# Two pairs of PSUM banks for Y, earlier statistics loads and written-out loops in a convolution and wavelet-mixing kernel

**Profile.** One profiled execution on the slowest core, in us unless ns is written; L12 is line 12 of the kernel. 1 busy time (PEld: TensorE's weight loads), 2 busy tenths in 40 slices (PEclk: granted clock), 3 DMA queues, 4 the chain that ended last, 5 costly groups with the idle time before them and its releaser, 6 DMA issues.

```text
span 3842.2 us, 145916 instructions
## 1 busy us (share of the span) xinstructions
PE 3447.6 (90%) x59253; PEld 3041.3 (79%) x59253; DVE 2638.3 (69%) x4421; ACT 2057.7 (54%) x3740; POOL 1578.0 (41%) x1420
## 2 busy tenths in 40 slices
PE   2899998989989899989999989999898988989988
PEld 2788787878878788777887778878787787878877
DVE  4776767767677676766757677676775767767676
ACT  1563645646365463655636556464664636646365
POOL 2543534344343443435425354353433434444343
PEclk8999999999999999999999999999999999999999
DMA  5133230322314123131332313323032230422314
GB/s 128 31 79 87 67 79 23 96 68 67 89 30 98 50 68 98 46 87 35 77 89 55 82 31 78 88 67 79 24 93 71 68 84 21 100 61 67 93 33 94
DMA packets 330290, 266.90 MB, mean 69 GB/s; under 512 B 266016, under 2 KB 297648, under 8 KB 329648
## 3 DMA queue, kind: packets, MB, share of 16 engines
q1 hardware_dynamic: 329648, 257.69, 27.6%
HBM read 122.62 MB, written 51.38 MB: 45 GB/s over the span
## 4 chain that ended last, share of the span: by engine, by line
issue 32%; PE 27%; POOL 21%; SPq 10%; DVE 4%; ACT 3%; DMA 2%; POOLq 1%; DVEq 0%; ACTq 0%
POOL R L1208 12%; PE PS L382 10%; PE PS L388 6%; POOL TL L1227 4%; SPq L284 4%; POOL RP L1218 3%; PE PS L497 3%; SPq L276 3%; PE PS L520 2%; DMA xc<-in_x 1%; PE PS L492 1%; SPq L298 1%; PE PS L483 1%; SPq L258 1%; ACT zr L720 1%
## 5 line engine op out<-in xcount | busy, mean ns | idle before, releaser
L1208 POOL TENSOR_TENSOR R<-zr,R 128x672 f16<-128x672 f32 x416 | 607.9, 1461 | 654.9 <-DVE R L1000 654.9
L829 DVE TENSOR_TENSOR Y<-PS,Y 128x256 f32 (+3 forms) x896 | 457.2, 552 | 203.4 <-ACT Y L728 202.2
L382 PE MATMUL PS<-w,xs 128*128 128x192 f16 (+2 forms) x6750 | 502.2, 234 | 99.4 <-DVE bank_sum L982 80.4
L382 PEld LDWEIGHTS PS<-w,xs 128*128 128x128 f16 x6750 | 483.0, 100 | 106.5 <-DVE bank_sum L982 85.0
L720 ACT ACTIVATE zr<-PS,b1s 128x448 f32<-128x448 f32 (+1 forms) x896 | 436.7, 540 | 205.6 <-POOL R L1208 175.5
L1212 POOL TENSOR_TENSOR xring<-xc,xring 128x896 f16<-128x896 f32 x112 | 205.7, 1837 | 828.1 <-ACT xring L751 828.1
L440 PE MATMUL PS<-zr,m1w 64*128 64x336 f16 x5376 | 464.6, 304 | 19.7 <-ACT zr L720 17.8
L993 DVE SCALAR_TENSOR_TENSOR zr<-PS,scol,zr 128x672 f16<-128x672 f32 x448 | 407.5, 913 | 98.2 <-ACT zr L712 94.3
L695 ACT CAST x<-PS 112x512 f32 (+1 forms) x224 | 131.3, 586 | 641.2 <-PE PS L388 641.2
L454 PEld LDWEIGHTS PS<-m2w,R 128*64 128x64 f16 x10752 | 224.0, 112 | 292.8 <-issue 201.5
L742 ACT CAST I<-PS 112x896 f16<-112x896 f32 x256 | 231.9, 906 | 381.4 <-PE PS L497 381.3
(11 more groups left out here) (133 smaller groups left out, 7905.2 us busy)
## 6 DMA issues: line engine op xcount, KB each, us to landing
xc<-in_x SPq DMA_DIRECT2D x448, 224.0 KB, 3.6
xs<-xring SPq DMA_DIRECT2D x476, 114.0 KB, 3.3
out<-O SPq DMA_DIRECT2D x256, 196.0 KB, 2.6
xp<-xring SPq DMA_DIRECT2D x476, 57.0 KB, 2.5
zr<-in_cw SPq DMA_DIRECT2D x17, 864.0 KB, 4.4
Y<-in_x SPq DMA_DIRECT2D x14, 224.0 KB, 5.8
cw_last<-in_cw SPq DMA_DIRECT2D x1, 288.0 KB, 3.0
xc<-in_m1raw SPq DMA_DIRECT2D x1, 256.0 KB, 2.8
```

The source lines that it names most:

```text
L382: mm(PS[:, 6 + slot, lo * C:(hi + 1) * C], xsw[:, bass.ds((kk * ROWS + row) * WP + dx, LW)], w16[:, w0:w0 + (hi - lo + 1) * C], start=(row ...
L829: return v.tensor_tensor(o, a, b_, op)
L1208: v.tensor_tensor(bands(slot, 1), rt[:, :, :, :], bands(slot, 0), ALU.subtract).then_inc(S["r_lo"], 1)
```

**Timings so far.**

| | before |
|---|---|
| median of 3 runs | 3830.45 us (3824.07 to 3834.17) |
| profiled execution, its own time | 3844.03 us |
| its span | 3842.2 us |
| TensorE matmul busy | 3447.6 us (90%) |
| VectorE busy | 2638.3 us (69%) |
| ScalarE busy | 2057.7 us (54%) |
| GpSimd busy | 1578.0 us (41%) |
| mean granted TensorE clock | 0.992 |

**Computes.**

```python
def _L0_conv_ref(x, conv_w, att_w1, att_w2):
    pooled = jnp.mean(x, axis=(2, 3))
    aw = jax.nn.softmax(jax.nn.relu(pooled @ att_w1.T) @ att_w2.T, axis=1)
    out = conv3x3(x, conv_w)                       # 4 experts, padding 1
    return jnp.einsum('bkohw,bk->bohw', out, aw)

def _svt(x, w1, w2, b1, b2):
    yl, yh = _dtcwt_fwd(x)                         # 13- and 19-tap filters by rows and columns, 6 complex bands
    ...
    r1 = relu(mult(xr, w1[0]) - mult(xi, w1[1]) + b1[0])
    i1 = relu(mult(xr, w1[1]) + mult(xi, w1[0]) + b1[1])
    r2 = mult(r1, w2[0]) - mult(i1, w2[1]) + b2[0]
    i2 = mult(r1, w2[1]) + mult(i1, w2[0]) + b2[1]
    return _dtcwt_inv(yl, yh2)

x = x + _L0_conv_ref(_gn(x), ...)
x = x + _svt(_gn(x), ...)
```

**Modification.** From the fourth group (number 3) Y goes to banks 4 and 7 for even groups and to 5 and 6 for odd ones, and `mix2` waits for the drain of the group two before. Bank 5 also holds small results of the next image's statistics, so VectorE reads them after the second of the first four mixing steps, no longer after the fourth, and TensorE waits for that read before group 3 writes Y. The first two chunk loads of the image after next are issued before the last store of an image. The inner loops of ScalarE, VectorE and GpSimd are written out.

```diff
-        Y_BANKS, Y_LAST = (4, 7), (5, 6)
+        Y_BANKS, Y_FIRST = ((4, 7), (5, 6)), 3
+        def y_banks(g):
+            return Y_BANKS[g % 2 if g >= Y_FIRST else 0]
-        def pairs(eng, first, last, body, unroll=2, skip=0):
-            with eng.Fori(skip, (last - first) // unroll) as t:
+        def pairs(first, last, body, unroll=2, skip=0):
+            for t in range(skip, (last - first) // unroll):
                 for o in range(unroll):
                     body(t * unroll + (first + o), o, t)
...
+            def first_loads_of(n, nn):
+                for q in range(2):
+                    sp.wait_ge(S["chunk_lo"], nn * NCH - 1 + q)
+                    sp.nop(nofuse=True)
+                    load_chunk(n, q)
             def measure_loads(n, nn):
-                for q in range(NCH + 2):
-                    if q >= 2:
-                        sp.wait_ge(S["bst_done"], nn * 2 * NCH + 2 * (q - 1))
-                    else:
-                        sp.wait_ge(S["chunk_lo"], nn * NCH - 1 + q)
+                for q in range(2, NCH + 2):
+                    sp.wait_ge(S["bst_done"], nn * 2 * NCH + 2 * (q - 1))
+                    sp.nop(nofuse=True)
                     load_chunk(n, q)
...
                 for e in range(1, NE):
+                    if p == 1 and e == NE - 1:
+                        first_loads_of(later, nn + 1)
                     store(e)
...
+            first_loads_of(1, 1)
             sp.wait_ge(S["bias_lo"], 1)
...
-            def mix2(u, p, g, slot, reuse, banks=Y_BANKS):
+            def mix2(u, p, g, slot):
+                banks = y_banks(g)
                 pe.wait_ge(S["r_hi"], u * NG + g + 1)
-                if reuse:
-                    pe.wait_ge(S["y_hi"], u * NG + g)
-                    pe.wait_ge(S["y_lo"], u * NG + g)
+                if g != 0 and g != Y_FIRST:
+                    used = g - 1 if g < Y_FIRST else g - 2
+                    pe.wait_ge(S["y_hi"], u * NG + used + 1)
+                    pe.wait_ge(S["y_lo"], u * NG + used + 1)
...
                 def step(g, o, t):
                     row_step(u, g, g)
                     mix1(u, p, g - 1, (o + 1) % 2, True)
-                    mix2(u, p, g - 2, o, True)
+                    if g - 2 == Y_FIRST:
+                        small_read()
+                    mix2(u, p, g - 2, o)
...
                 for o in range(4):
-                    step(2 + o, o, 0, o > 0)
-                between()
-                pairs(dve, 2, NG, step, unroll=4, skip=1)
+                    step(2 + o, o, 0, y_banks(o), o > 0)
+                    if o == 1:
+                        between()
+                pairs(2, NG, step, unroll=4, skip=1)
```

More of the change, by code:

```diff
@@ L288, in load_experts, with store_and_split @@
                 sp.dma_start(cw, A["cw"][:, 0:(NEXP - 1) * TAPS]).then_inc(cw_in, 16)
-            def store_and_split(n, u, p, after, nn):
+            def store_and_split(n, u, p, after, later, nn):
                 if p == 1:
@@ L344, in _ @@
             with sp.Fori(0, B) as b:
-                nxt = (b + 1) % B
+                nxt, later = (b + 1) % B, (b + 2) % B
                 measure_loads(nxt, b + 1)
                 for p in range(UNITS):
-                    store_and_split(b, b * UNITS + p, p, nxt, b + 1)
+                    store_and_split(b, b * UNITS + p, p, nxt, later, b + 1)
             for s in range(2):
+                sp.wait_ge(xc_in[s], (B * NCH + 1) * 32)
                 sp.wait_ge(xs_in[s], (B + 1) * 128 * XS_CHUNKS[s])
@@ L533, in shift_sums, with mixing @@
                 i.then_inc(S["shift_sums"], 1)
-            def mixing(u, p, sums, early, between):
+            def mixing(u, p, sums, early, between, small_read):
                 if p == 0:
@@ L545, in mixing @@
                 early()
-                mix2(u, p, 0, 0, False)
+                mix2(u, p, 0, 0)
                 row_step(u, 3, 3)
                 mix1(u, p, 2, 0, True)
-                mix2(u, p, 1, 1, True)
+                mix2(u, p, 1, 1)
                 between()
@@ L562, in mixing @@
                 rows_low(u, 0)
-                mix2(u, p, NG - 2, 0, True)
-                mix2(u, p, NG - 1, 1, False, Y_LAST)
+                mix2(u, p, NG - 2, 0)
+                mix2(u, p, NG - 1, 1)
                 rows_low(u, 1)
@@ L674, in next_moments @@
                     group_moments(b + 1)
-                mixing(u0, 0, lambda: shift_sums(b), scale_row, next_moments)
+                mixing(u0, 0, lambda: shift_sums(b), scale_row, next_moments,
+                       lambda: pe.wait_ge(S["a_chain"], (b + 1) * A_LINKS + A_MOMENTS + 1))
                 inverse(u0, 0, lambda: None,
                         lambda: pe.wait_ge(S["a_chain"], (b + 1) * A_LINKS + A_MOMENTS + 1))
-                mixing(u1, 1, lambda: None, lambda: None, lambda: attention_hidden(b + 1))
+                mixing(u1, 1, lambda: None, lambda: None, lambda: attention_hidden(b + 1),
+                       lambda: pe.wait_ge(S["a_chain"], (b + 1) * A_LINKS + A_HIDDEN))
                 inverse(u1, 1, lambda: attention_logits(b + 1),
@@ L723, in r_full, with y_hi @@
                 ins.then_inc(S["r_full"], 1)
-            def y_hi(u, g, banks=Y_BANKS):
+            def y_hi(u, g, banks):
                 act.wait_ge(S["m2_done"], u * NG + g + 1)
@@ L759, in mixing, with step @@
                 r_full(u, p, 0, False)
-                def step(g, o, t, first=False):
+                def step(g, o, t, banks=None, first=False):
                     z_hi(u, p, g, o % 2)
                     r_full(u, p, g - 1)
-                    y_hi(u, g - 2)
+                    y_hi(u, g - 2, banks or Y_BANKS[o % 2])
                     if first:
@@ L769, in mixing @@
                 for o in range(4):
-                    step(2 + o, o, 0, o == 0)
-                pairs(act, 2, NG, step, unroll=4, skip=1)
+                    step(2 + o, o, 0, y_banks(o), o == 0)
+                pairs(2, NG, step, unroll=4, skip=1)
                 r_full(u, p, NG - 1)
-                y_hi(u, NG - 2)
-                y_hi(u, NG - 1, Y_LAST)
+                y_hi(u, NG - 2, y_banks(NG - 2))
+                y_hi(u, NG - 1, y_banks(NG - 1))
                 if p == 0:
@@ L810, in _ @@
                 conv(b, 1, 1, False)
-                pairs(act, 2, NCONV - 2, lambda kk, o, t: conv(b, kk, o, True))
+                pairs(2, NCONV - 2, lambda kk, o, t: conv(b, kk, o, True))
                 conv(b, NCONV - 2, 0, True)
@@ L1000, in r_hi, with y_lo @@
                 v.tensor_copy(bands(slot, 0), rt[:, :, :, :]).then_inc(S["r_hi"], 1)
-            def y_lo(u, g, banks=Y_BANKS):
+            def y_lo(u, g, banks):
                 dve.wait_ge(S["y2_hi"], u * NG + g + 1)
@@ L1042, in mixing, with step @@
                 r_hi(u, 0, 0, False)
-                def step(g, o, t, reuse=True):
+                def step(g, o, t, banks=None, reuse=True):
                     z_lo(u, p, g, o % 2)
@@ L1048, in step @@
                     r_hi(u, g - 1, (o + 1) % 2, reuse)
-                    y_lo(u, g - 2)
+                    y_lo(u, g - 2, banks or Y_BANKS[o % 2])
                     if o == 1:
@@ L1058, in mixing @@
                 tt(bands(1, 1), rt[:, :, :, :], bands(1, 0), ALU.subtract).then_inc(S["r_lo"], 1)
-                y_lo(u, NG - 2)
-                y_lo(u, NG - 1, Y_LAST)
+                y_lo(u, NG - 2, y_banks(NG - 2))
+                y_lo(u, NG - 1, y_banks(NG - 1))
                 if p == 0:
@@ L1137, in bank @@
                     measure(nn, kk, o // 2, o % 2, t + 1)
-                pairs(dve, 0, NCONV - 2, bank, unroll=4)
+                pairs(0, NCONV - 2, bank, unroll=4)
                 conv(b, NCONV - 2, 0)
@@ L1254, in mixing @@
                 after()
-                pairs(pool, 2, NG, step, unroll=4, skip=1)
+                pairs(2, NG, step, unroll=4, skip=1)
             v.memset(xs[:, 0, :], 0.0)
@@ L1278, in _ @@
                 conv(b, 1, 1)
-                pairs(pool, 2, NCONV, lambda kk, o, t: conv(b, kk, o))
+                pairs(2, NCONV, lambda kk, o, t: conv(b, kk, o))
                 power("pow1", "g_chain", b * G_LINKS + G_POW, gcol[:, 3, :], gcol[:, 2, :],
```

**Forecast.** TensorE was taken to bound both places of the change, losing time to waits for VectorE. From 3830 us, 45 us (banks), 35 us (loads, 15 images) and 8 us (first image) were taken off: about 3742 us, range 3700 to 3788 us.

**Outcome.** Run time went down by 1.0%.

The changed kernel takes 3788.41 us (median of 4 runs, 3787.7 to 3791.74) against 3828.66 us before (median of 4, 3824.07 to 3834.17): ratio 0.9896, 95% interval 0.9879 to 0.9913. That is about 40 us faster, less than half of the 88 us that were forecast, and 0.4 us above the forecast range.

The account below looks back on a forecast made before the run.

Parts of the forecast that it names:

- 45 us from the second pair of banks: TensorE's wait before the second mixing product: each group shrinks about 0.18 us, over perhaps 250 groups.
- 43 us from the earlier loads: Waits for late statistics chunks: 2 to 3 us in each of 15 images, 35 us, and perhaps 8 us in the first.
- nothing from the written-out loops: Inner loops of ScalarE, VectorE and GpSimd: they sit on engines with slack, so given no gain.
- the loop through the rectified values: Mixing: ScalarE fills the single buffer, VectorE rounds, GpSimd takes the remainder; 3.23 us a turn, the limit for a group.
- the sentence on the other side: Strongest case for slower: straight code brings instruction waits, moved statistics hold VectorE up; near 3850 us; slower has chance 0.03.
- The price on the other side: Loss set against the gains in the case for slower: 3 us for each of 32 units, ending near 3850 us.
- Its other half: Case for slower: straight code three times as long makes ScalarE and VectorE wait for instructions; no separate size given.

**Why the prediction was wrong in size.**

**The main cause.** Forecast were 45 us from the second pair of banks, 43 us from the earlier loads and nothing from the written-out loops; the whole change gave 40 us. The earlier loads by themselves gave 17.6 us. The rest lies in the mixing stages, where the banks and the loops take the same wait away. With the loads in place and hardware loops, the second pair, with the statistics moved forward for it, gave 11 us (ratio 0.9954 to 0.9925), and writing the loops out then gave another 11 us (0.9925 to 0.9896): 39.8 us in all. The loops are the stronger of the two. On one pair of banks they alone gave 36.8 us (0.9954 to 0.9858), and the second pair with the moved statistics then took 14.6 us away again (0.9858 to 0.9896). So the main cause of the gain in the mixing is a part that the forecast gave nothing, and the 48 us that are missing are 34 us too many for the banks and 25 us too many for the loads, less the 11 us that the loops brought. Without that part the kernel took 3802.41 us; that the measured time misses the range by only 0.4 us is luck.

**Two pairs of banks were to give 45 us: 0.18 us in each of some 250 groups, until the loop through the rectified values holds the group.** This step failed, in its count and not in its limit. With two pairs and hardware loops four steady groups take 3.25 us each on average, against 3.41 us before, and one turn of the loop is 3.24 us, where 3.23 us were read. But 250 groups are those of both units of an image, and only the second units got shorter, by 1.0 us each and 16.1 us together; the first units together took 0.2 us longer. GpSimd paces their first groups, and the moved statistics took there what the later groups gained (the next paragraph has the numbers). With written-out loops the wait for Y had already shrunk from 0.33 to below 0.1 us: the steady groups take 3.18 us on one pair and 3.18 us on two, and a second pair with the statistics read a step later ended at 0.9863, beside 0.9858 for one pair: no difference.

**That the moved statistics may hold VectorE up stood only in the sentence on the other side.** It belonged in the sum, which put it at nothing. Read after the second mixing step, four small operations hold VectorE for 1.23 us just where GpSimd paces the first unit of an image: TensorE idles 1.47 us once per image, and in the whole change the first units gained only 0.2 us each. Read one step later, with nothing else changed, the kernel took 3777.8 us, 12.6 us less by the ratios, and the mixing stages of the first units together were 8.4 us shorter in the trace. So nearly all that the second pair lost is the place of these four operations. The price on the other side, 3 us in each of 32 units, was far too high beside these 12.6 us, and with it the sum is 3838 us (3742 and 96), not the 3850 us given. Its other half, that straight code makes ScalarE and VectorE wait for instructions, could at most be the one stop of VectorE per image that came with it, 6 us in all.

**"The written-out loops sit on engines that have slack, and I give them nothing."** This step failed too. ScalarE, VectorE and GpSimd are idle 45, 30 and 58% of the span in the profile after, but they stand in chains that TensorE waits for, and in a chain counts how soon each starts after its release, the end of the work that it waits for. With hardware loops ScalarE's copy of Y started 0.97 us after TensorE's last matmuls of it began and VectorE's subtraction 0.78 us after that; with written-out loops it was 0.88 and 0.62 us. In the other chain, the one through the rectified values, VectorE's rounding started 0.12 us after the end of ScalarE's fill with hardware loops and 0.04 us with written-out ones, and one turn fell from 3.24 to 3.15 us; GpSimd started 0.08 us after the rounding in both. A hundred nanoseconds per link do not show in busy shares, and the row that hid them named only "VectorE, Y". In the trace of before, a register instruction of 0.10 us on VectorE, which waits for the copy's semaphore, stands between the end of ScalarE's copy and the start of the subtraction, and none when the loops are written out; the program has some 3,300 instructions fewer for the same work (146,131 and 142,803 with the same banks' order and early loads). That the register work behind the wait is the delay is what the rows suggest; no run took it away by itself. The Trainium skill has a rule that fits, in "Perfetto Trace Analysis" under "Per-engine timelines": an instruction of VectorE or ScalarE is decoded and then waits in a queue, while one that the sequencer handles alone waits for its semaphores at the sequencer. By it a register instruction that carries the wait keeps the next instruction undecoded until the release; the gaps of 0.19 and 0.03 us between the end of ScalarE's copy and VectorE's start (1433.44 to 1433.63, 1406.35 to 1406.38) agree.

**The loads were to give 35 us in 15 images and 8 us in the first.** This step failed in size: alone they gave 17.6 us. The first image gave 12 us, more than forecast; the other fifteen share some 5.6 us. Two things were misread. The profiled execution of before was 3844.03 us, 15 us above the median, and the long chunk waits that were read there belong in part to it: with the loads alone put back late in the changed kernel, the convolutions sum to 884.9 us in the trace, 16 us less than the 900.9 us of before. And the loads moved little: the sync engine issues them behind four ring copies of the last chunk, so VectorE still idled 54.7 us for chunks against 84.6 us before. Whether issuing them ahead of those copies gives more was not tried.

**What to carry to other kernels.**

When an engine that is half idle stands in a chain that the bottleneck waits for, measure the time from each release to the start of what was released, not the engine's busy share; here the gaps were 0.03 and 0.04 us with written-out loops and 0.19 and 0.12 us with hardware loops. Before a second buffer is added to remove a wait, look at what the next limit is (here 3.18 us a group on one pair of banks and on two), in how many of the stages it holds, and at what has to move to make room for the buffer. Parts of a change that shorten the same wait do not add up, so their gains depend on the order in which they are put in: the loops gave 36.8 us on one pair of banks and 11 us on two. And set the profiled execution's own time beside the timed runs before a wait in it is multiplied by the number of its occurrences.

**What the runs showed of the hardware that was not expected.**

Written-out code was not free of stops either: VectorE idles about 0.38 us for nothing that the profile shows before the same aggregate of the statistics in every image, 6.1 us in 16, in each of the four kernels with written-out loops and in none of the three with hardware loops. TensorE loses it in full: its wait right behind is 0.91 us in those four and 0.54 us in the other three. What the stop is stays open.

VectorE's rounding of the rectified values takes 0.51 us in the steady groups, and in the kernel after 1.05 to 1.18 us in 46 of the 47 cases in which it runs beside GpSimd's copies of the low band, in the first groups of a first unit. The Trainium skill, "SBUF — State Buffer" under "Terms", says that the two share a port pair that one holds for a whole instruction while the other is blocked; these durations agree, and no run here took GpSimd's copies away to show it.
